# Letting the convolution of a Mamba block read its input from PSUM

**Profile.** How to read it: one execution, slowest core, us unless ns; L and a number is a source line. 1 busy time by engine, 2 the same in 40 slices (tenths; PEclk the granted TensorE clock), 3 DMA queues, 4 the chain that set the end, 5 groups by cost and what they waited for, 6 DMA issues and landing times.

```text
span 976.3 us, 11528 instructions
## 1 busy us (share of the span) xinstructions
PE 465.6 (48%) x2234; PEld 309.2 (32%) x2235; DVE 650.3 (67%) x1170; ACT 504.5 (52%) x1094; POOL 544.1 (56%) x531
## 2 busy tenths in 40 slices
PE   4978674431111101111111588845524766788763
PEld 3745442220000000000000455413322554566652
DVE  0799999967978867999999265626754625554111
ACT  1657677559858856767676588731101212222121
POOL 3256566554665653656566343312155788888885
PEclk9988897765555555555555699965556978988887
DMA  6321100000000000000000000026300132223333
GB/s 187 104 63 42 42 0 1 0 1 1 0 0 0 0 0 1 0 0 0 0 0 0 1 0 1 0 92 207 108 0 22 28 38 36 40 36 40 43 41 28
DMA packets 27072, 29.35 MB, mean 30 GB/s; under 512 B 3622, under 2 KB 22860, under 8 KB 26684
## 3 DMA queue, kind: packets, MB, share of 16 engines
q0 software_dynamic: 11872, 10.15, 7.2%
q1 hardware_dynamic: 14432, 18.03, 5.9%
q10 hardware_dynamic: 732, 0.75, 0.2%
HBM read 20.13 MB, written 8.65 MB: 29 GB/s over the span
## 4 chain that ended last, share of the span: by engine, by line
DVE 21%; POOL 19%; issue 16%; PE 8%; ACT 6%; DVEq 3%; DMA 2%; ACTq 1%; SPq 1%; POOLq 0%
POOL out L1318 11%; POOL work L1308 6%; DVE work L820 5%; DVE work L801 3%; DVE work L816 2%; PE bank L889 2%; ACT bank L706 2%; DVE work L793 2%; PE bank L210 1%; DMA x_rows<-work 1%; DVE work L807 1%; DVE xs L1163 1%; DVEq L793 1%; PE bank L897 1%; POOL work L1223 1%
## 5 line engine op out<-in xcount | busy, mean ns | idle before, releaser
L688 PE MATMUL bank<-bc,sel 96*128 (+3 forms) x84 | 30.0, 357 | 266.3 <-DVE work L801 245.5
L855 POOL TENSOR_TENSOR work<-work 128x416 f32<-128x416 f32 (+2 forms) x84 | 89.8, 1069 | 66.5 <-DVE work L820 63.6
L1318 POOL DMA_INDIRECT out<-xs,work x64 | 109.8, 1716 | 25.5 <-issue 17.7
L688 PEld LDWEIGHTS bank<-bc,sel 96*128 (+1 forms) x84 | 8.8, 104 | 297.4 <-issue 194.6
L859 POOL TENSOR_TENSOR xs<-xs,work 128x416 f32 (+3 forms) x84 | 89.4, 1064 | 18.8 <-POOL work L855 18.8
L1308 POOL DMA_INDIRECT work<-x_rows,work x64 | 74.2, 1159 | 36.7 <-issue 18.9
L706 ACT ACTIVATE bank<-dt,work,negA 128x208 f32 (+3 forms) x168 | 83.0, 528 | 18.0 <-issue 15.3
L1409 DVE TENSOR_TENSOR xs<-bank,xn 128x512 f32<-128x512 f32 x16 | 11.0, 689 | 120.1 <-PE bank L1356 114.3
L1390 ACT ACTIVATE xs<-bank,vec 128x512 f32<-128x512 f32 x64 | 44.0, 687 | 79.1 <-PE bank L1346 77.6
L1356 PE MATMUL bank<-dt,xs 128*128 128x128 f32 x512 | 64.8, 288 | 0.1
L807 DVE SCALAR_TENSOR_TENSOR work<-bank,work 128x416 f32<-128x416 f32 (+2 forms) x84 | 50.6, 603 | 19.0 <-ACT bank L720 11.8
(11 more groups left out here) (189 smaller groups left out, 1400.5 us busy)
## 6 DMA issues: line engine op xcount, KB each, us to landing
first<-patches_in SPq DMA_DIRECT2D x16, 432.0 KB, 3.1
dt<-w_in SPq DMA_DIRECT2D x2, 2048.0 KB, 10.1
x_rows<-work SPq DMA_DIRECT2D x8, 256.0 KB, 2.3
out<-work SPq DMA_DIRECT2D x8, 256.0 KB, 2.3
work<-txt_in SPq DMA_DIRECT2D x16, 64.0 KB, 2.9
work<-x_rows,work POOLq DMA_INDIRECT x64, 2.5
out<-xs,work POOLq DMA_INDIRECT x64, 3.3
sel<-sel_c_in POOLq DMA_DIRECT2D x1, 768.0 KB, 8.7
```

Of the source, the lines that this page charges most:

```text
L855: nc.gpsimd.tensor_tensor(x.body_bh(s_w[x.v]), x.body_bh(s_w[x.v]), x.per_token(s_c[x.v]), ALU.mult).then_inc(S["out"], 1)
L1318: pool.indirect_dma_start(out, bass.IndirectOffsetOnAxis(ap=idx[:, e, g:g + 1], axis=0), oute[u % 2][:, j, :], None, compute_op=ALU.add).t ...
```

**Old kernel.**

| | before |
|---|---|
| median of 3 runs, us | 980.78 |
| profiled execution, us | 978.47 |
| its span, us | 976.3 |
| granted TensorE clock, mean | 0.709 |
| VectorE busy, us (share) | 650.3 (67%) |
| ScalarE busy, us (share) | 504.5 (52%) |
| GpSimd busy, us (share) | 544.1 (56%) |
| TensorE matmul busy, us (share) | 465.6 (48%) |

**Task.**

```python
h = concat([tok(x), txt], axis=1)            # (16, 272, 128)
xz = layernorm(h) @ in_w.T + in_b            # only x_ is made here, 256 channels; z comes later
x_ = xz[..., :256]
xc = causal_conv(x_, conv_w, K=4, padding=[(3, 0)], per channel)   # zeros ahead of token 0
x_ = silu(xc + conv_b)
dt = softplus((x_ @ xp_w[32:].T + xp_b[32:]) @ dt_w.T + dt_b)
... # scan over T, gate, output projection, norm, routed experts
```

**Change tried.** The padded tile, its clearing and ScalarE's copy go. VectorE's convolution reads banks 2 and 3. The tap for the newest token comes first and covers all 272 tokens; the tap k tokens back covers tokens k to 271. The projection's bias times the sum of the four taps is folded into the constant that the first tap adds (`tap_bias`), and tokens 0 to 2, which have fewer taps, get the surplus taken off again (`tap_fix`), in one operation of 2 x 3 columns per batch. The constants are made once, in seven small operations. TensorE's projection of batch b now waits for `conv_ok` of batch b-1, where it waited for the copy of batch b-1.

```diff
@@ -255,7 +255,8 @@
         dlog = [view(first, 2 * KT * TI + KT * P + i * NH * T, NH, T) for i in range(2)]
         tokr_s = m.take(P, rows=3)
         tokc_s = m.take(TI, rows=3)
-        xpad = m.two(NH, T + KC - 1)
+        tap_sum, tap_fix = m.take(NH, KC), m.take(NH, KC)
+        tap_bias = m.take(NH)
         norm_in = Norm("norm_in", hT, xn, tok_ev, m)
         EARLY = [(vec[:, :], vecs), (tokw_s, tokw), (tokr_s, tok_rows), (tokc_s, tok_cols), (meanm[:, :], mean_c),
                  (inw_s[:, :], inw), (convw_s[:, :], convw)]
@@ -453,7 +454,7 @@
 
             def inproj(b, s):
                 pe.wait_ge(norm_in.out, b + 1)
-                freed(pe, in_ev, b, 1)
+                freed(pe, conv_ok, b, 1)
                 for h in range(NH):
                     mm = nc.tensor.matmul(bank[2 + h][:, 0:T],
                                           inw_s[:, h * P:(h + 1) * P], row(xn, b), start=True, stop=True)
@@ -472,15 +473,6 @@
                 act.wait_ge(tok_mm, b + 1)
                 nc.scalar.copy(row(hT, b)[:, 0:TI], bank[0][:, 0:TI]).then_inc(tok_ev, 1)
 
-            def pad(b, s):
-                act.wait_ge(in_mm, b + 1)
-                freed(act, conv_ok, b, 2)
-                for h in range(NH):
-                    a = nc.scalar.activation(xpad[s][:, h, KC - 1:], bank[2 + h][:, 0:T], ACT.Identity,
-                                             bias=vec[:, V_INB + h:V_INB + h + 1])
-                a.then_inc(in_ev, 1)
-
-
             def c_e(b, s):
                 act.wait_ge(conv_ok, b + 1)
                 apart(act)
@@ -496,30 +488,49 @@
                 apart(act)
                 nc.scalar.activation(both(dtx, b), both(dtx, b), ACT.Exp, scale=-1.0).then_inc(c_sig, 1)
             setup, sp_a, sp_e, sp_l, rows, middle, skip = steps_act(act)
-            pipelined(act, (c_e, 5), (norm_in.act_square, 1), (c_l, 5), (evict, 0), (c_s, 5), (pad, 3),
+            pipelined(act, (c_e, 5), (norm_in.act_square, 1), (c_l, 5), (evict, 0), (c_s, 5),
                       (norm_in.act_rstd, 1), (setup, 6), (sp_a, 6), (rows, 6), (sp_e, 6), (middle, 8), (sp_l, 6),
                       (skip, 9))
 
         def start_dve(dve):
-            for s in range(2):
-                nc.vector.memset(xpad[s][:, :, 0:KC - 1], 0.0).then_inc(pads_ok, 1)
             dve.wait_ge(consts_in, 16 * len(EARLY))
             nc.vector.tensor_scalar(nvec[:, :], vec[:, V_INB:V_INB + 2 * NH], -1.0, None, ALU.mult).then_inc(nvec_ok, 1)
-            dve.wait_ge(pads_ok, 2)
+
+
+            taps = convw_s[:, :].rearrange("p (h k) -> p h k", k=KC)
+            nc.vector.tensor_copy(tap_sum[:, :, KC - 1:], taps[:, :, 0:1]).then_inc(taps_ok, 1)
+            for k in range(1, KC):
+                dve.wait_ge(taps_ok, k)
+                c = KC - 1 - k
+                nc.vector.tensor_tensor(tap_sum[:, :, c:c + 1], tap_sum[:, :, c + 1:c + 2], taps[:, :, k:k + 1],
+                                        ALU.add).then_inc(taps_ok, 1)
+            dve.wait_ge(taps_ok, KC)
+            dve.wait_ge(nvec_ok, 1)
+            nc.vector.tensor_tensor(tap_fix, tap_sum, nvec[:, 0:NH].rearrange("p (h o) -> p h o", o=1).to_broadcast(
+                [P, NH, KC]), ALU.mult).then_inc(taps_ok, 1)
+            dve.wait_ge(taps_ok, KC + 1)
+            nc.vector.tensor_tensor(tap_bias.rearrange("p (h o) -> p h o", o=1), vec[:, V_CB:V_CB + NH].rearrange(
+                "p (h o) -> p h o", o=1), tap_fix[:, :, 0:1], ALU.subtract).then_inc(taps_ok, 1)
+            dve.wait_ge(taps_ok, KC + 2)
+            MISSING = KC - 1
+            TAPS = NH * KC
 
             def conv(b, s):
 
-                dve.wait_ge(in_ev, b + 1)
+                dve.wait_ge(in_mm, b + 1)
                 for k in range(KC):
+                    if k == MISSING:
+                        dve.wait_ge(conv_tap, b * TAPS + NH * k)
+                        early = both(xs, b)[:, :, 0:MISSING]
+                        nc.vector.tensor_tensor(early, early, tap_fix[:, :, 1:], ALU.add).then_inc(conv_tap, 1)
                     for h in range(NH):
-                        tap = convw_s[:, h * KC + k:h * KC + k + 1]
-                        x_k, to = xpad[s][:, h, k:k + T], both(xs, b)[:, h, :]
+                        tap = convw_s[:, h * KC + KC - 1 - k:h * KC + KC - k]
+                        x_k, to = bank[2 + h][:, 0:T - k], both(xs, b)[:, h, k:T]
                         if k == 0:
-                            a = nc.vector.tensor_scalar(to, x_k, tap, vec[:, V_CB + h:V_CB + h + 1], ALU.mult,
-                                                        ALU.add)
+                            a = nc.vector.tensor_scalar(to, x_k, tap, tap_bias[:, h:h + 1], ALU.mult, ALU.add)
                         else:
 
-                            dve.wait_ge(conv_tap, b * 7 + (NH * k + h - 1))
+                            dve.wait_ge(conv_tap, b * TAPS + (NH * k + h - 1))
                             a = nc.vector.scalar_tensor_tensor(to, x_k, tap, to, ALU.mult, ALU.add)
                         a.then_inc(conv_ok if k == KC - 1 and h == NH - 1 else conv_tap, 1)
             setup, relu, series, series_end = steps_dve(dve)
```

More of the change, by code:

```diff
@@ L242, in dve_scale @@
                 dve.tensor_tensor(row(self.dst, b), row(self.dst, b), self.rsb[s], ALU.mult).then_inc(self.out, 1)
-        (consts_in, late_in, tok_mm, tok_ev, in_mm, in_ev, conv_tap, conv_ok, c_exp, c_log, c_sig, x_ok, pads_ok,
+        (consts_in, late_in, tok_mm, tok_ev, in_mm, conv_tap, conv_ok, c_exp, c_log, c_sig, x_ok, taps_ok,
          nvec_ok, negA_exp, negA_ok) = (
-            sem(n) for n in ("consts_in", "late_in", "tok_mm", "tok_ev", "in_mm", "in_ev", "conv_tap", "conv_ok",
-                             "c_exp", "c_log", "c_sig", "x_ok", "pads_ok", "nvec_ok", "negA_exp", "negA_ok"))
+            sem(n) for n in ("consts_in", "late_in", "tok_mm", "tok_ev", "in_mm", "conv_tap", "conv_ok",
+                             "c_exp", "c_log", "c_sig", "x_ok", "taps_ok", "nvec_ok", "negA_exp", "negA_ok"))
         batch_in = [sem(f"batch_in{s}") for s in range(2)]
```

**Predicted.** VectorE was taken to bound the first stage. About 13 turns going from 13.1 to 13.7-15.8 us lose 8 to 35 us, less some 7 us in turns that only gain: middle +14 us, so 995 us, between 977 and 1016.

**Outcome.** The kernel now needs 7.6% more time.

The changed kernel takes 1055.3 us (median of 4 runs, 1052.23 to 1059.62), the one before 981.14 us beside it: a ratio of 1.076, 95% interval 1.073 to 1.080. It is slower by 74 us, five times what was forecast, and outside the range.

The account below looks back on a forecast made before the run.

Parts of the forecast that it names:

- VectorE sets the pace of the first stage: First stage: VectorE bounds it, with no gap worth naming in one batch turn of 13.1 us.
- The convolution falls to 3.6 us a batch: VectorE's convolution in the first stage: from 6.0 to about 3.6 us, a gain of 2.4 us a turn.
- The late release puts projection, variance, dt matmuls and absolute value in front of the relu, 5.2 to 6.5 us a turn: First stage, ahead of VectorE's relu: banks held until the convolution ends leave VectorE idle 5.2 to 6.5 us a turn.
- A turn takes 13.1 us before: First stage of the kernel before: one batch turn, read between 125.25 and 138.36 us, takes 13.1 us.
- The rest of VectorE's turn gains up to 1 us: VectorE's other operations of a first-stage turn: up to 1 us gained from meeting GpSimd less.
- the case that was to speak for a faster kernel: First stage: GpSimd's work fits the gaps, VectorE's turn 7.5 us, full TensorE clock; turn 12.7, kernel about 970 us; faster: 0.11.
- The turns without dt matmuls only gain, 7 us: First-stage turns lacking a projection or dt matmuls: they only gain, some 7 us in all.

**Why the direction was right and the size wrong.**

**The main cause.** The changed kernel is 74 us slower because the convolution now holds the two projection banks until its last tap, and TensorE, which works through its steps in a fixed order, stands with the next projection ahead of the dt matmuls. VectorE's next operation, the relu, needs those matmuls. So VectorE and TensorE take turns where they had worked side by side: VectorE's idle time ahead of the relu went from 4.3 to 82.7 us in all. Three runs show it. With that wait alone put into the kernel before (its copy and its convolution kept) it took 1071.9 us against 980.4, and VectorE waited 85.3 us ahead of the relu there. With the changed kernel's projection moved to the end of TensorE's turn, it took 963.6 us instead of 1055.3. The same order in the kernel before took 980.0 us, so that the order is worth nothing by itself.

**The step that failed.** The prediction put the kernel 14 us slower (995 us): thirteen turns 0.6 to 2.7 us longer, less 7 us in the others. Its wait was nearly right. Wrong was what it took VectorE's own work of a turn to gain: from 13.1 us to 8.5 to 9.3, that is 3.8 to 4.6 us. In the traces it went from 11.4 to 10.5 us, a gain of 0.9, and a turn grew by 5.2 us. The sum doesn't follow from its own terms either: 13.1 us less 2.4 for the convolution and up to 1 for the rest, plus 5.2 to 6.5 of waiting, make 14.9 to 17.2 us and not 13.7 to 15.8, and with them the kernel would have been forecast at 997 to 1027 us, still too fast.

The prediction's steps, one by one:

- *VectorE sets the pace of the first stage.* Right: between 60 and 180 us of the kernel before VectorE was busy for 117.6 of 120 us, and in the changed kernel for 71.2.
- *The convolution falls to 3.6 us a batch.* Right: 60.6 / 16 = 3.8 us against 6.0. In the twelve turns from the second relu to the fourteenth the gain was 2.5 us a turn, and 2.4 had been put. With the projection last in both kernels this is worth 16 us (980.0 to 963.6), less than the convolution's busy time fell; the end of this section says where the rest went.
- *The late release puts projection, variance, dt matmuls and absolute value in front of the relu, 5.2 to 6.5 us a turn.* Right in mechanism and a little low in size: 6.0 to 7.8 us in twelve turns, 6.6 in the mean. Before, though, this chain ran beside VectorE's series and not beside its convolution: the projection began at 126.73 us and the absolute value at 131.01, the convolution at 131.05. It includes the projection at a granted clock of 0.50, that is 1.2 GHz, 2.17 us instead of the 1.18 that it takes at 1.00, after 8.87 us of idle TensorE. The clock is a part of the wait and not its cause: all matmuls of the first stage took 164.8 us instead of 148.7, which is 16 of 76 us at most, and 10 of 91 in the kernel with the wait alone. With the projection last, too, one took 2.17 us, and that kernel was faster than before.
- *A turn takes 13.1 us before.* Wrong. That was one long turn, 125.25 to 138.36 us, read as if it were all of them; from the second relu to the fourteenth it was (194.62 - 58.21) / 12 = 11.4 us. The turns differ by how the convolution meets GpSimd: in that long turn the six multiply-adds took 4.69 us, in others 2.55 us. The whole convolution cost 7.5 us in it, against 6.0 in the mean, and the mean gain of 2.4 us doesn't belong to such a turn.
- *The rest of VectorE's turn gains up to 1 us.* Wrong in sign. The turn of the changed kernel was (270.94 - 71.78) / 12 = 16.6 us, of which 6.1 us were waiting ahead of the relu (eleven waits, 73.5 us); so VectorE's own part took 10.5 us where 8.5 to 9.3 was put, and 7.5 in the case that was to speak for a faster kernel. From the relu to the convolution it took 6.7 us instead of 5.2. GpSimd starts its batch when the rows behind the dt matmuls have come, so it lost its head start as well, and its two wide products now fall upon VectorE's predicated copy and the multiply-add ahead of it: these rose from 1054 to 1566 ns and from 967 to 1237 ns. Time that one operation no longer loses beside GpSimd, another loses. The kernel with the wait alone, whose convolution was not changed, shows the same: these two rose to 1646 and 1376 ns, and the convolution fell to 73.5 us.
- *The turns without dt matmuls only gain, 7 us.* Wrong: there the variance and the next mean stand behind the held projection, and VectorE's centring waits for that mean, 2.9 and 2.2 us in two turns where it had not waited. A product that TensorE makes once for the dt bias stands behind a projection as well; VectorE waited 6.0 us for it instead of 0.7. And little was to be gained there: the first two convolutions from SBUF took 3.2 us each and the third 4.9, the new ones 3.7. At the first relu the changed kernel was 56.69 - 45.41 = 11.3 us behind, at the second 71.78 - 58.21 = 13.6 us; of this, 1.4 us was there before the first projection, where the token matmuls of the second batch took 3.11 us instead of 1.74; they took 3.25 us in the kernel before with the projection last, too, so this is probably not the change's doing.

Together: 12 turns x (16.6 - 11.4) = 63 us, and 13.6 us before them, make the 76 us by which the last relu is late (283.56 against 207.31). The forecast was 14: thirteen turns by 1.65 us, less 7. A turn was put 1.7 us too long before and 1.85 us too short after (14.75 at the middle against 16.6), which is 43 us in twelve turns; the first turns lost 13.6 us instead of gaining 7, which is 21 more; the waits came in twelve turns and not thirteen, which takes 1.7 off.

**Where the gain of reading PSUM comes from.** With GpSimd idle, the convolution from SBUF is the cheaper one. In the first turns with a convolution, where GpSimd has nothing to do yet, the kernel before shows in its timeline

```profile
28.55 0.75 DVE L518 TENSOR_SCALAR xs<-work,convw_s,vec 128x272 f32<-128x272 f32 x2
29.21 2.56 DVE L523 SCALAR_TENSOR_TENSOR xs<-work,convw_s,xs 128x272 f32<-128x272 f32 x6
```

that is 3.2 us, and later, with GpSimd busy throughout,

```profile
163.81 2.77 DVE L518 TENSOR_SCALAR xs<-work,convw_s,vec 128x272 f32<-128x272 f32 x2
166.50 5.83 DVE L523 SCALAR_TENSOR_TENSOR xs<-work,convw_s,xs 128x272 f32<-128x272 f32 x6
...
163.49 1.58 POOL L428 TENSOR_TENSOR dtx<-dt,xs 128x544 f32<-128x544 f32 x1 [0.20 <-POOL bc L416]
165.03 1.39 POOL L536 TENSOR_TENSOR xs<-xs,dtx 128x544 f32<-128x544 f32 x1
166.38 1.39 POOL L423 TENSOR_TENSOR dt<-first,work 128x544 f32<-128x544 f32 x1
```

8.5 us. The convolution of the changed kernel takes 3.7 to 3.8 us early and late. The run with GpSimd's wide operations cut shows the same by experiment: the turn of the kernel before fell from 11.4 to 8.07 us and its first tap from 1200 to 412 ns; the changed kernel with the projection last went from (178.45 - 57.07) / 12 = 10.1 to 8.98 us, its taps unmoved. What reading from PSUM buys in this kernel is distance from GpSimd, no more. The Trainium skill has the rule in "SBUF — State Buffer", section "Who interferes with whom": a VectorE instruction with two SBUF inputs contends with a GpSimd instruction that reads SBUF, one in a two-port mode contends with GpSimd, and one with at most one SBUF input outside those modes doesn't. The trace agrees: the multiply-add with one input in PSUM took 477 to 499 ns in all 96 cases, whatever GpSimd did; the one with both in SBUF took 497 ns in the mean in the early turns above and 1035 ns in the late one.

The Trainium skill's "PSUM — Partial Sum Buffer", in its summary of rules, has "Evacuate promptly", for want of room. This case shows nothing of the want of room; here the price of not doing so came by another way, the order of one engine's queue, and was 91 us in the run with that wait alone.

How the cheaper convolution became only 16 us can be read from VectorE's groups in the two kernels with the projection last. The convolution's busy time fell by 32.6 us (95.4 to 62.8). VectorE's other operations of the stage took 10.3 us more, above all the multiply-add ahead of the predicated copy (897 to 1151 ns) and the first operation of the series (490 to 677 ns), and VectorE waited 4.0 us more. That leaves about 18 us, and the last predicated copy does begin 18.2 us earlier (195.8 against 214.0). So other operations and waits took back more than two fifths of what the convolution gained.

What stays open: why the meetings with GpSimd fall on just these operations, which no run set apart, and the exact share of the lower clock in the wait, of which only an upper bound is shown.

**What to carry to other kernels.**

When a consumer is let read a PSUM bank directly, the copy that goes was also what freed the bank: ask which instruction of the producer waits for the bank next, and what stands behind it in that engine's queue. If the critical engine's next input stands there, put the held step last; here this turned a loss of 74 us into a gain of 17 us. And take the length of a turn from many turns: in a pipeline in which two engines meet at changing places, a single turn can be off by 15%.

**What the runs showed of the hardware that was not expected.**

The same fp32 VectorE operation on 128 x 272 elements from SBUF, with per-partition scalars (the first tap), took 417 ns in the mean beside an idle GpSimd, 1430 ns beside a busy one, and 1528 ns at worst; from PSUM it took 539 to 555 ns in all 32 cases. The slower source was thus the faster one in the kernel. For the multiply-add the source made no difference by itself: 497 ns with both inputs in SBUF beside an idle GpSimd, 486 ns with one of them in PSUM.
